# Two to three extra wide products in each unit step of the first stretch of a graph-attention and transformer kernel

## The chip, the cores and the metric

The kernel runs on one core of one Trainium2 chip. The metric is the device time of one execution in microseconds (us), as the median of several runs. [...]

## The reference

Four batch elements (B = 4) of 256 tokens with 256 features pass through two layers; this is the reference without its setup:

```python
x = x + gat_twice(ctx_512, adj=layernorm(x))    # two graph-attention layers, 8 heads of 32
x = x + ffn(layernorm(x))                       # attention (16 query, 4 key heads of 128) and 8 experts, 2 per token

# one graph-attention layer of one batch element, h = head
feat = einsum('nf,hfo->hno', x, W)
e = leaky_relu(attn_self[:, :, None] + attn_neigh[:, None, :], 0.2) + MASK_VAL * (1.0 - adj)
out = elu(softmax(e) @ feat + b)
```

In this reference adj is not a matrix of zeros and ones, but the layer norm of x, so that the mask is computed for each batch element. The second stage is a root-mean-square norm, attention with rotary position and a causal mask, a projection, and experts that are weighted by the two largest gates of each token.

## The kernel before, in words

Four engines and the DMA queue run one program. Each engine's instructions are written out step by step from one list, PLAN (48 steps a round). Its first loop, **the first stretch**, has 48 steps. In step s stand the graph attention of batch 0 at step s, `gat(0, s)`, that of batch 1 six steps behind, `gat(1, s - 6)` (BEHIND = 6), and `prep(0, s)`, which norms batch 0 for the second stage. Then follow four rounds of 48 steps, one for each batch element, in which the second stage of one batch element (`tail`) runs beside the graph attention of the batch element two further on. Within an engine the order is fixed; between engines semaphores order the work.

A graph-attention layer of one batch element has eight **units** (two heads and 128 queries each). A unit's way through the engines, with the line of each piece:

- TensorE L468: the sums of self and neighbour terms of two heads, a product of 512 columns (`zb<-pair_r,pair_l`; the second batch's buffers are lent from others, so its rows read `bank<-v_sb,pT`)
- ScalarE (ACT) L685: copies it to zs
- VectorE (DVE) L949: leaky relu, into lr; L958, one step later: adds the mask and takes the extreme of each row (gmn)
- GpSimd (POOL) L794: shifts by that extreme (`tt<-tt,gmn`; in the second batch `qT<-qT,gmn`)
- TensorE L476: four transposes (TRANS_LAG = 4 steps after L468); ScalarE L690: exponential; TensorE L487: eight short products with the features (PV_LAG = 5), in rows of the page x8 records.

Layer 0 has its units of batch 0 in steps 5 to 12, layer 1 in steps 28 to 35 (UNIT_AT); for batch 1 each is six steps later. So L476 of batch 0 stands in steps 9 to 16 and of batch 1 in steps 15 to 22, and in layer 1 in steps 32 to 39 and 38 to 45. L487 stands one step after each. Between the layers, steps 17 to 27, stand the ends of layer 0 (DVE L965 to L975, transposes L495 in step 20, DVE copy L988), and the start of layer 1: products L444 in step 22, transposes L452 and products L458 in step 24, and pairs built by ScalarE (L678) and by GpSimd (L786) in step 26; batch 1 has them six steps later, its pairs in step 32. VectorE also multiplies layer 1's weights with its attention vectors in steps 14 and 15 (`apply_terms`, L1194 and L1195). In step 44 VectorE and GpSimd norm the new x of batch 0 (L905 to L894, then GpSimd L772 to L776), in step 46 VectorE writes hn (L1001), and in step 47 TensorE transposes it (L505).

At the end of step s of the first stretch TensorE also runs `keep_clock(WAKE.get(s, 0))` (L649): that many products of 128 x 512 columns in bf16 (L637), of the identity with a repeat of the identity. Their result goes to bank 4, which nothing reads in the first stretch; they wait for no semaphore and set none. The table WAKE (lines 82 and 83) is all that says how many stand in which step.

Of the kernel before, what the change touches and what calls it, by code (L numbers as in the profile page):

```python
# [78 lines left out]
SET, SEQ, XS = (0, 1, 0, 0), (0, 0, 1, 2), 3  # L79
BEHIND = 6  # L80
TERMS1_AT, ROPE_AT = (14, 15), (25, 26, 27)
WAKE = {2: 3, 4: 2, 6: 3, 7: 3, 8: 14, 25: 3, 26: 3, 27: 3, 28: 4, 29: 4, 30: 10, 47: 10}
WAKE.update({s: 1 for s in tuple(range(9, 25)) + tuple(range(31, 47))})

TERMS_AT = (1, 22)
PARTS_AT = (2, 24)
# [89 lines left out]
def block_program(nc, x, ctxT, w0, w1, gat_rows, norm_cols, qk_rows, wqkv, wo, wgate, wgu, wd, consts, spread, out):  # L176
    ctx = ExitStack()
    with ctx:
# [249 lines left out]
        def _(pe):  # L428
# [205 lines left out]
            def keep_clock(n):  # L634

                for _ in range(n):
                    pe.matmul(bank[BANKS - 1][:, :], identb[:, :], identb[:, :].unsqueeze(1).broadcast_to([P, 4, P]), start=True, stop=True)  # L637
# [3 lines left out]
            for what, b, s in PLAN:  # L641
# [4 lines left out]
                elif what == "prep":  # L646
                    prep(b, s)
                    if b == 0:
                        keep_clock(WAKE.get(s, 0))  # L649
                else:  # L650
# [642 lines left out]
```

How the kernel before makes its waits and increments, by code:

```python
        def filled(eng, b, w):  # L356
            k, i = PLACE[w]
            eng.wait_ge(full[k], b * FILLS[k] + i + 1)
# [1 line left out]
        def emptied(eng, b, w):  # L361
            k, i = PLACE[w]
            eng.wait_ge(free[k], b * FILLS[k] + i + 2)
# [19 lines left out]
        @block.sync  # L384
# [1 line left out]
            def load_inputs(b):  # L386
                i, q = SET[b], SEQ[b]
                if q:
                    sp.wait_ge(c_used[i], q)
                sp.dma_start(cin[i], ctxT[b]).then_inc(in_c[i], 16)
                if q:
                    sp.wait_ge(x_used[i], q)
                sp.dma_start(xin[i], x[b].rearrange("(t p) d -> p t d", p=P)).then_inc(in_x[i], 16)
# [1 line left out]
            def store(b):  # L395
                for t in range(T):
                    sp.wait_ge(y_ready, b * T + t + 1)
                    sp.dma_start(out[b][t * P:(t + 1) * P, :], yo[:, t, :]).then_inc(out_free, 16)
# [15 lines left out]
            sp.dma_start(wo_sb[:, :, :], wo.rearrange("(h p) n -> p h n", p=P)).then_inc(in_o, 16)  # L414
            sp.dma_start(wgate_sb[:, :, :], wgate.rearrange("(k p) n -> p k n", p=P)).then_inc(in_gu, 16)
            for m in range(2):
                sp.dma_start(wgu_sb[:, m, :, :], wgu[m].rearrange("(k p) n -> p k n", p=P)).then_inc(in_gu, 16)
            sp.dma_start(wd_sb[:, :, :], wd.rearrange("(j p) n -> p j n", p=P)).then_inc(in_d, 16)
            for b in range(2, B):
                load_inputs(b)
            for b in range(B):
                store(b)
            sp.wait_ge(out_free, 16 * T * (B + 1))
```

## Time and profile before

| what | value |
|---|---|
| median of 3 runs | 693.23 us (693.15 to 696.1) |
| the profiled execution's own time | 689.64 us |
| its span, first to last instruction | 687.8 us |
| mean granted clock over the span | 0.916 |
| TensorE busy (PE) | 640.0 us, 93% of the span |
| VectorE (DVE), ScalarE (ACT), GpSimd (POOL) busy | 434.1, 269.3, 294.3 us |

A busy TensorE is not one at its peak: a product counts as busy from its start to its modelled end, at either clock. The first stretch ends at about 160 us, with the first products of the second stage (L559 at 160.54). Times in the rows below are from the span's start.

### The profile page before, as it was taken

How to read it: one execution, taken by the hardware profiler on the slowest of the kernel's cores; microseconds unless marked ns; L12 is line 12 of the kernel's file. 1: busy time of each engine (PE TensorE's matmuls, PEld its weight loads, DVE VectorE, ACT ScalarE, POOL GpSimd, SP SyncE). 2: the span in 40 equal slices, each digit the busy share in tenths (PEclk: the TensorE clock that was granted, in tenths of full speed). 3: DMA queues.
4: the chain of work that ended last, by engine and by line, in shares of the span. 5: the costliest groups of instructions: out<-in, count | busy, mean ns of one | idle time of the engine just before them, and what ended most of it. 6: DMA issues, size and time to landing. Idle time of an engine off the chain costs nothing.

```text
span 687.8 us, 10285 instructions
## 1 busy us (share of the span) xinstructions
PE 640.0 (93%) x3234; PEld 468.0 (68%) x3234; DVE 434.1 (63%) x1279; ACT 269.3 (39%) x653; POOL 294.3 (43%) x588
## 2 busy tenths in 40 slices
PE   4899987999979999998979999998999998999998
PEld 1478945884558778973658779764677874576786
DVE  5695367546985738768975648856563564675363
ACT  2433135323646633305557534214671113575020
POOL 1362129233886425026885424057851015873000
PEclk9955597558999999999989999999999999999999
DMA  8910000000000000000000000000000000000000
GB/s 272 386 48 1 1 0 1 1 15 1 5 1 1 1 0 1 2 24 8 1 1 2 1 0 2 0 16 0 1 1 1 1 1 16 1 1 1 0 1 16
DMA packets 8729, 14.41 MB, mean 21 GB/s; under 512 B 908, under 2 KB 7372, under 8 KB 8420
## 3 DMA queue, kind: packets, MB, share of 16 engines
q1 hardware_dynamic: 8676, 13.76, 5.8%
q8 instruction: 27, 0.44, 0.3%
q14 instruction: 26, 0.21, 0.1%
HBM read 12.70 MB, written 1.05 MB: 20 GB/s over the span
## 4 chain that ended last, share of the span: by engine, by line
PE 68%; DVE 16%; POOL 5%; issue 5%; ACT 4%; DMA 1%; DVEq 0%; POOLq 0%; SPq 0%; ACTq 0%
PE bank L615 14%; PE bank L513 9%; PE ob L487 6%; PE bank L573 5%; PE bank L592 4%; PE bank L637 4%; PE bank L487 4%; PE tb L476 3%; PE bank L559 3%; PE bank L476 2%; DVE ssq L1023 2%; PE bank L588 2%; PE bank L584 2%; ACT prob L726 2%; DVE tt L958 2%
## 5 line engine op out<-in xcount | busy, mean ns | idle before, releaser
L559 PE MATMUL bank<-wqkv_sb,hT 128*128 128x512 f32 x192 | 90.6, 610 | 0.8 <-ACT v_sb L702 0.8
L836 POOL TENSOR_TENSOR m<-early,rope_s 128x256 f32<-128x256 f32 x80 | 73.2, 938 | 33.9 <-ACT early L707 33.4
L726 ACT ACTIVATE prob<-bank,sneg,rms 128x128 f32<-128x128 f32 (+1 forms) x128 | 64.0, 509 | 59.6 <-DVE sneg L1052 59.4
L513 PE MATMUL bank<-m,wgu_sb 128*128 128x128 f32 (+1 forms) x480 | 85.6, 329 | 0.9 <-DVE early L1099 0.8
L794 POOL TENSOR_SCALAR tt<-tt,gmn 128x256 f32<-128x256 f32 x96 | 60.6, 642 | 56.7 <-DVE gmn L958 56.4
L513 PEld LDWEIGHTS bank<-m,wgu_sb 128*128 128x128 f32 x480 | 70.9, 191 | 9.0 <-DVE early L1099 2.2
L852 POOL TENSOR_SCALAR prob<-prob,srcp 128x128 f32<-128x128 f32 (+1 forms) x128 | 53.5, 435 | 48.2 <-DVE srcp L1123 48.0
L573 PE MATMUL bank<-kT,qT 128*128 128x128 f32 (+1 forms) x256 | 61.4, 356 | 1.8 <-ACT prob L726 1.8
L615 PE MATMUL bank<-wo_sb,qT 128*128 128x256 f32 x256 | 59.0, 382 | 0.7 <-ACT qT L732 0.7
L559 PEld LDWEIGHTS bank<-wqkv_sb,hT 128*128 128x128 f32 x192 | 34.7, 193 | 35.8 <-issue 32.5
L487 PEld LDWEIGHTS ob<-feat,gpT 128*128 128x128 f32 x384 | 57.3, 227 | 0.3
L487 PE MATMUL ob<-feat,gpT 128*128 128x33 f32 x384 | 56.3, 296 | 0.0
L615 PEld LDWEIGHTS bank<-wo_sb,qT 128*128 128x128 f32 x256 | 47.5, 190 | 10.1 <-issue 4.4
L707 ACT ACTIVATE early<-bank 128x512 f32<-128x512 f32 x40 | 24.1, 602 | 74.9 <-PE bank L559 74.9
L1051 DVE TENSOR_REDUCE smx<-bank 128x2 f32<-128x512 f32 (+1 forms) x48 | 33.0, 687 | 29.2 <-PE bank L575 26.4
L949 DVE SCALAR_TENSOR_TENSOR lr<-zs 128x512 f32<-128x512 f32 x48 | 36.8, 767 | 21.9 <-ACT zs L685 20.8
L573 PEld LDWEIGHTS bank<-kT,qT 128*128 128x128 f32 x256 | 40.7, 195 | 14.1 <-issue 6.3
L958 DVE CUSTOM_DVE_ANT_0 tt<-lr,maskv 128x256 f32<-128x256 f32 x96 | 45.8, 512 | 1.6 <-issue 1.6
L685 ACT ACTIVATE zs<-zb 128x512 f32<-128x512 f32 x48 | 28.7, 598 | 45.7 <-PE zb L468 45.6
L1020 DVE TENSOR_TENSOR m<-early,rope_c 128x512 f32<-128x512 f32 x40 | 29.4, 735 | 19.7 <-ACT early L707 19.7
L615 PE MATMUL bank<-wd_sb,early 128*128 128x256 f32 x176 | 40.6, 384 | 0.0
L742 ACT ACTIVATE pT<-bank 128x256 f32<-128x256 f32 x44 | 16.9, 384 | 58.8 <-PE bank L513 46.3
(200 smaller groups left out, 1227.3 us busy)
## 6 DMA issues: line engine op xcount, KB each, us to landing
wqkv_sb<-wqkv_dram SPq DMA_DIRECT2D x1, 3072.0 KB, 12.5
wgu_sb<-wgu_dram SPq DMA_DIRECT2D x2, 1408.0 KB, 10.9
wo_sb<-wo_dram SPq DMA_DIRECT2D x1, 2048.0 KB, 17.9
wd_sb<-wd_dram SPq DMA_DIRECT2D x1, 1408.0 KB, 14.9
out_dram<-rows SPq DMA_DIRECT2D x8, 128.0 KB, 1.7
xin<-x_dram SPq DMA_DIRECT2D x3, 256.0 KB, 2.9
rows<-gat_rows_dram SPq DMA_DIRECT2D x2, 256.0 KB, 2.8
kT<-x_dram SPq DMA_DIRECT2D x1, 256.0 KB, 4.2
```

The lines of the kernel that those rows point to most:

```text
L476: mm = pe.transpose(tb[i][:, (h * T + m) * P:(h * T + m + 1) * P], tt[i][:, k % 3, h, m * P:(m + 1) * P], ident)
L487: mm = pe.matmul(ob[i][:, hh * FE:(hh + 1) * FE], gpT[i][:, k % 3, h, m, :], feat[i][:, m, hh, :], start=(m == 0), stop=(m == T - 1))
L513: mm = pe.matmul(ps[:, m * N + c0:m * N + c1], wgu_sb[:, m, k, n * P:(n + 1) * P], tokT[:, k, c0:c1], start=(k == 0), stop=(k == KT - 1))
L559: mm = pe.matmul(ps[:, :], hT[:, k, t * P:(t + 1) * P], wqkv_sb[:, k, c * G * HD:(c + 1) * G * HD], start=(k == 0), stop=(k == KT - 1))
L573: pe.matmul(ps[:, i * nk:(i + 1) * nk], qT[:, G * g + h, t * P:(t + 1) * P], kT[:, g, 0:nk], start=True, stop=False)
L615: mm = pe.matmul(bank_of(w)[:, 0:D], lhs[:, k, t * P:(t + 1) * P], rhs[:, k, :], start=(k == 0), stop=(k == end - 1))
L726: ins = act.activation(prob[:, n % 5, i * nk:(i + 1) * nk], ps[:, i * nk:(i + 1) * nk], ACT.Exp, bias=sneg[:, n, i:i + 1], scale=rq(g, t, ...
L794: ins = pool.tensor_scalar(tt[i][:, k % 3, h, :], tt[i][:, k % 3, h, :], -1.0, gmn[i][:, k % 3, h:h + 1], ALU.mult, ALU.add)
L836: ins = pool.tensor_tensor(dst[:, :, c, :], src[:, :, 1 - c, :], s_, ALU.mult)
L852: ins = pool.tensor_scalar(part_, part_, srcp[:, n, i:i + 1], 1.0, ALU.mult, ALU.mult)
L949: dve.scalar_tensor_tensor(lr[i][:, k % 2, :], zs[i][:, k % 2, :], 0.2, zs[i][:, k % 2, :], ALU.mult, ALU.min)\
L958: ins = dve.tensor_tensor_reduce(tt[i][:, k % 3, h, :], lr[i][:, k % 2, h * N:(h + 1) * N], maskv[i][:, t, :], 1.0, 3e38, ALU.add, ALU.min ...
```

## The change

The table of wide products by step, and nothing else. The steps that lose or gain:

| steps | before | now |
|---|---|---|
| 9 to 13 | 1 each | 3 each |
| 14 to 24 | 1 each | 2 each |
| 25, 26, 27 | 3 each | 4 each |
| 30 | 10 | 4 |
| 31 | 1 | 12 |
| 32 to 36 | 1 each | 3 each |
| 37 to 46 | 1 each | 2 each |

In all there are 143 products where there were 94. Steps 2 to 8, 28, 29 and 47 are unchanged.

```diff
-WAKE = {2: 3, 4: 2, 6: 3, 7: 3, 8: 14, 25: 3, 26: 3, 27: 3, 28: 4, 29: 4, 30: 10, 47: 10}
-WAKE.update({s: 1 for s in tuple(range(9, 25)) + tuple(range(31, 47))})
+WAKE = {2: 3, 4: 2, 6: 3, 7: 3, 8: 14, 25: 4, 26: 4, 27: 4, 28: 4, 29: 4, 30: 4, 31: 12, 47: 10}
+WAKE.update({s: 3 for s in (9, 10, 11, 12, 13, 32, 33, 34, 35, 36)})
+WAKE.update({s: 2 for s in tuple(range(14, 25)) + tuple(range(37, 47))})
```

The new table has one line more, so every line below it has a number higher by one in the changed kernel. Only TensorE's order differs. Steps 17 and 18 on TensorE, before (ob is batch 0, bank batch 1):

```order
L487 MATMUL ob<-feat,gpT 128x33 x4
L468 MATMUL bank<-v_sb,pT 128x512
L476 MATMUL bank<-cst,qT 128x128 x4
L487 MATMUL bank<-pT,prob 128x33 x4
L637 MATMUL bank<-identb 128x512
L468 MATMUL bank<-v_sb,pT 128x512
L476 MATMUL bank<-cst,qT 128x128 x4
L487 MATMUL bank<-pT,prob 128x33 x4
L637 MATMUL bank<-identb 128x512
```

The same steps now:

```order
L488 MATMUL ob<-feat,gpT 128x33 x4
L469 MATMUL bank<-v_sb,pT 128x512
L477 MATMUL bank<-cst,qT 128x128 x4
L488 MATMUL bank<-pT,prob 128x33 x4
L638 MATMUL bank<-identb 128x512 x2
L469 MATMUL bank<-v_sb,pT 128x512
L477 MATMUL bank<-cst,qT 128x128 x4
L488 MATMUL bank<-pT,prob 128x33 x4
L638 MATMUL bank<-identb 128x512 x2
```

One product more stands at the end of each step, behind the unit's own work and ahead of the next step's; nothing has changed places. Steps 30 to 32 on TensorE, from batch 0's third unit of layer 1, before:

```order
L468 MATMUL zb<-pair_r,pair_l 128x512
L452 MATMUL bank<-identb,parts 48x128 x2
L458 MATMUL bank<-w1x,kT 128x256 x4
L637 MATMUL bank<-identb 128x512 x10
L468 MATMUL zb<-pair_r,pair_l 128x512
L637 MATMUL bank<-identb 128x512
L468 MATMUL zb<-pair_r,pair_l 128x512
L476 MATMUL tb<-cst,tt 128x128 x4
L637 MATMUL bank<-identb 128x512
```

And now:

```order
L469 MATMUL zb<-pair_r,pair_l 128x512
L453 MATMUL bank<-identb,parts 48x128 x2
L459 MATMUL bank<-w1x,kT 128x256 x4
L638 MATMUL bank<-identb 128x512 x4
L469 MATMUL zb<-pair_r,pair_l 128x512
L638 MATMUL bank<-identb 128x512 x12
L469 MATMUL zb<-pair_r,pair_l 128x512
L477 MATMUL tb<-cst,tt 128x128 x4
L638 MATMUL bank<-identb 128x512 x3
```

The long run of products has moved behind the fourth unit's sums, so these start six products earlier and the fifth unit's five products later; the first transposes are followed by three products.

## Rows read from the trace of the kernel before

**Rows 1.** The page: chain that ended last (first 200 us, by line), and the granted clock.

```profile
PEclk9955597558999999999989999999999999999999
by line: PE bank L637 13.4%; PE bank L487 12.4%; PE ob L487 9.3%; PE bank L476 7.6%; issue 6.6%; PE tb L476 4.5%; PE bank L468 3.7%; DVE tt L958 3.2%; PE zb L458 2.9%; POOL v_sb L786 2.0%; PE bank L458 2.0%; DVE lr L949 1.9%; DVE ssq L1023 
```

**Rows 2.** Windows: start:end, length, busy us (count) by engine, PEclk, DMA, GB/s.

```profile
29.10:34.09 4.99, 3.87 (x25) 2.49 (x25) 3.73 (x13) 4.57 (x9) 2.39 (x4) 1.00 1.02 407
34.09:88.70 54.61, 54.61 (x223) 44.78 (x221) 31.06 (x99) 16.27 (x31) 19.43 (x31) 0.50 0.05 18
101.10:110.90 9.80, 8.31 (x52) 5.42 (x51) 7.81 (x25) 7.89 (x15) 7.51 (x8) 1.00 0.01 2
109.20:112.60 3.40, 1.78 (x13) 1.21 (x11) 3.40 (x8) 1.55 (x3) 3.40 (x4) 1.00 0.00 0
112.60:160.39 47.79, 45.56 (x187) 36.84 (x187) 24.07 (x80) 12.08 (x22) 17.47 (x37) 0.50 0.03 6
```

**Rows 3.** Timeline (start us, us, what) of TensorE, steps 35 and 36, layer 1.

```profile
108.86 0.66 PE L476 MATMUL tb<-cst,tt 128*128 128x128 f32 x4
109.36 0.98 PE L487 MATMUL ob<-feat,gpT 128*128 128x33 f32 x8
110.27 0.39 PE L468 MATMUL bank<-v_sb,pT 48*128 48x512 bf16 x1
110.59 0.39 PE L637 MATMUL bank<-identb 128*128 128x512 bf16 x1
113.39 1.12 PE L476 MATMUL tb<-cst,tt 128*128 128x128 f32 x4 [2.41 <-POOL tt L794]
```

**Rows 4.** Timeline of TensorE: two runs of ten wide products, and the end of the stretch.

```profile
98.53 2.32 PE L637 MATMUL bank<-identb 128*128 128x512 bf16 x10
...
154.36 1.11 PE L505 MATMUL tb<-cst,m 128*128 128x128 f32 x4 [1.44 <-DVE m L1001]
155.27 4.47 PE L637 MATMUL bank<-identb 128*128 128x512 bf16 x10
```

**Rows 5.** Timeline of TensorE (steps 10, 11, 18), and GpSimd's shifts for steps 17, 18.

```profile
30.85 0.63 PE L476 MATMUL tb<-cst,tt 128*128 128x128 f32 x4 [0.24 <-ACT gpT L690]
...
33.20 0.39 PE L468 MATMUL zb<-pair_r,pair_l 48*128 48x512 bf16 x1 [0.69 <-ACT zs L685]
...
64.30 1.12 PE L476 MATMUL bank<-cst,qT 128*128 128x128 f32 x4
...
50.91 0.97 POOL L794 TENSOR_SCALAR qT<-qT,gmn 128x256 f32<-128x256 f32 x2 [2.69 <-DVE gmn L958]
54.38 0.94 POOL L794 TENSOR_SCALAR qT<-qT,gmn 128x256 f32<-128x256 f32 x2 [2.49 <-DVE gmn L958]
```

**Rows 6.** Windows, as in rows 2.

```profile
37.90:54.20 16.30, 16.30 (x69) 13.45 (x68) 15.42 (x48) 6.69 (x12) 9.75 (x12) 0.50 0.00 0
64.30:87.17 22.87, 22.87 (x98) 20.49 (x98) 6.98 (x24) 3.89 (x7) 4.06 (x8) 0.50 0.00 1
33.20:64.30 31.10, 30.91 (x126) 24.43 (x126) 24.42 (x75) 11.78 (x21) 16.26 (x24) 0.51 0.12 42
114.64:147.12 32.48, 32.48 (x140) 27.72 (x139) 19.53 (x65) 10.97 (x20) 10.59 (x20) 0.50 0.03 9
113.39:152.91 39.52, 39.52 (x169) 33.94 (x169) 19.88 (x67) 11.67 (x21) 16.06 (x36) 0.50 0.03 7
```

**Rows 7.** Timeline: TensorE's wait in step 28, then GpSimd's pairs in step 32.

```profile
93.03 1.04 PE L444 MATMUL bank<-w1x,kT 128*128 128x16 f32 x8 [1.80 <-DVE kT L988]
...
106.14 5.16 POOL L786 TENSOR_SCALAR v_sb<-pT,cst 48x256 bf16<-48x256 bf16 x4
```

**Rows 8.** Timeline: the last links before L505, on GpSimd and VectorE.

```profile
150.66 0.20 POOL L776 TENSOR_TENSOR ln_y<-ln_y,ln_a 128x4 f32<-128x4 f32 x1
...
144.29 0.29 DVE L974 TENSOR_SCALAR prob<-prob 128x256 f32<-128x256 f32 x1 [1.09 <-ACT prob L694]
...
153.57 0.73 DVE L1001 TENSOR_SCALAR m<-x,ln_mv,ln_y 128x256 f32<-128x256 f32 x2
```

## The prediction

> **What bounds the kernel now.** I read first the page's row of the granted clock: nearly every slice stands at 9 except two blocks of 5 in the first quarter [rows 1]. The chain of waits over the first 200 us is mostly TensorE, and its largest single line is L637, the wide products themselves, with 13.4% [rows 1]. The windows then give the two blocks: 34.09 to 88.70 and 112.60 to 160.39, at 0.50, which is 1.2 GHz, with TensorE busy for 54.61 of 54.61 and 45.56 of 47.79 us, and VectorE for 31.06 and 24.07 [rows 2]. So about 102 us of the first stretch are bound by TensorE at the lower level. At 2.4 GHz the same work would not be bound by it everywhere, and the question is where the others then take over.
>
> What TensorE did before each fall: from 29.10 to 34.09 it was busy 3.87 of 4.99 us, with one wide product a step; from 109.20 to 112.60 only 1.78 of 3.40, as it waited 2.41 us for a shift by GpSimd [rows 2, 3]. Between, from 101.10 to 110.90, the same kind of steps held 2.4 GHz while it was busy 8.31 of 9.80 [rows 2]. So the fall is tied to how little TensorE had to do, and more products in its waits are a plausible hold; they are no hold where the wait is longer than they are.
>
> **The prices.** A run of ten products took 2.32 us with the last of them 0.39 long: (2.32 - 0.39)/9 = 0.21 us each at 2.4 GHz; at 1.2 GHz (4.47 - 0.61)/9 = 0.43 [rows 3, 4]. A unit's transposes and short products take 0.50 + 0.91 us from start to start at 2.4 GHz, and its L468 0.32 [rows 3]. The change is 49 products: 10.5 us at the one price and 21 at the other, if none were hidden. No instruction of another engine and no DMA is moved, and no wait is added; what is queued behind the products is TensorE's next step, and behind that ScalarE's copy.
>
> **Part 1, steps 9 to 18, -9.0 us.** The two products more in each of steps 9 and 10 (0.84 us) lie in front of TensorE's waits for ScalarE, 0.24 us ahead of 30.85 and 0.69 ahead of 33.20 [rows 5], and cost nothing; if that cover were gone, 0.84. They fill these gaps, so I take the clock to hold there. What then bounds it? VectorE: from 37.90 to 54.20 it was busy 15.42 of 16.30 us, with batch 1's mask, two batches' units and the terms of layer 1, although TensorE ran at half rate [rows 6]. That work hardly waited for TensorE, so it gets no faster. Its products are GpSimd's shifts, and the one for batch 1's fourth unit ended at 54.38 + 0.94 = 55.32; TensorE's transposes of that unit (step 18) stood at 64.30 [rows 5]. At full rate TensorE would be there at 33.20 + 31.10/2 + 10 products (steps 11 to 17: three steps with two, four with one) x 0.21 = 50.9 [rows 6], 4.4 us before the shift. So the transposes move from 64.30 to 55.3, **-9.0**. The bound on the low side is no gain (the clock fell before); above, no more than this, since the shift does not move.
>
> **Part 2, steps 18 to 27, +2.6 us.** Those 4.4 us are waits, and most come last, as the shifts at 50.91 and 54.38 stand 3.47 us apart [rows 5] and step 17 has only 0.50 + 0.91 + 0.32 + 2 x 0.21 = 2.15 us of work in that time [rows 3]. That is 1.3 of 3.5 us idle, more than in the stretch ahead of the first fall (1.12 of 4.99). I take it that the clock falls there, at about 55 us. From 64.30 to the end of L458 at 87.17 TensorE ran 22.87 us at half rate without a gap [rows 6]; in steps 18 to 23 stand six products more, 6 x 0.43 = **+2.6**. The end of L458 comes 6.4 us earlier. The four more in steps 24 to 27 (0.9 to 1.7 us) end in front of the 1.80 us in which TensorE waits for VectorE's copy [rows 7], and cost nothing; without that cover, up to +1.7. Six long runs of products and L458 bring the clock back, as at 88.70.
>
> **Part 3, steps 28 to 36, 0 us.** Step 30 loses six and step 31 gains eleven, steps 32 to 35 gain eight: 13 x 0.21 = 2.7 us. They delay TensorE ahead of the 2.41 us for which it waits at 113.39 [rows 3]. That wait ends with GpSimd, which spent 5.16 us on batch 1's pairs just before [rows 7], and does not depend on the products. About half of the 2.7 us is taken up by shorter waits for ScalarE (9.80 - 8.31 = 1.5 us of them [rows 2]), so a wait of about 1.1 us should be left, and step 36 starts where it did. Bounds: -1 (the unit before is shifted earlier) and +1. With that wait halved, and three products a step on either side of it, I take the clock to hold, but this is the weakest step.
>
> **Part 4, steps 36 to 47, -13.0 us.** If it holds, TensorE needs 39.52/2 + 12 products x 0.21 = 22.3 us from 113.39, to 135.7, where it needed until 152.91 [rows 6]. But L505 then waits for a chain: VectorE's work from 114.64 to 147.12, 19.53 us busy [rows 6]; with the gaps it had when it was full (16.30/15.42, so 20.6), and 1.09 for ScalarE's exponential, that ends at 136.3; GpSimd's norm, from 147.12 to 150.66 + 0.20, is 3.7 us, and hn 0.8 until L505 [rows 4, 8]. L505 starts at 140.9 where it stood at 154.36, -13.5; with half a microsecond for waits, **-13.0**. The wait ahead of L505 grows from 1.44 to about 5 us, and the ten products behind it bring the clock back as now. Bounds: +5.2 (the clock falls in step 36: 12 x 0.43) and -13.5.
>
> **The sum:** -9.0 + 2.6 + 0 - 13.0 = -19.4. The profiled execution took 689.64 us, 1.84 more than its span; that is 3.6 less than the median of 693.23, so on the median the forecast is **673.8 us**. The later rounds have the same order and work, and I let them cost the same.
>
> **The rivals.**
> *The clock holds throughout.* Then part 2 is 22.87/2 + 6 x 0.21 + about 1.5 of waits for VectorE = 14.2 us, and L458 ends at 69.5, 17.7 earlier: -17.7 - 13.0 = -30.7, **662.5**. For it: VectorE's waits in step 17 could be shorter. Against it: the 1.3 of 3.5 us. [...]
>
> *It holds in layer 0 as forecast and falls at step 36*, where half the wait is left: -6.4 + 5.2 = -1.2, **692**. *It holds all through layer 0 and falls at step 36:* -17.7 + 5.2, **680.7**. *It falls early in layer 0 and holds in layer 1:* 16 products (steps 11 to 23) x 0.43 = +6.9, - 13.0, **687.1**.
>
> *The products hold nothing.* The clock falls where it fell, in step 11 and in step 36, and every product behind that is paid in full on a busy TensorE: 6.9 + 12 x 0.43 = +12.1, **705.3**. It decides if the granted clock is 0.50 by step 14. For it: the other lines of a step are short products and transposes, which the wide ones only add to. [...]
>
> **Chances.** Forecast 0.36; held throughout 0.20; fall at step 36 alone 0.16; layer 0 held and fall at step 36 0.10; early fall, layer 1 held 0.06; no hold 0.12. The measurement can tell about 0.5% (3.5 us), so 692 is mostly "the same": faster 0.36 + 0.20 + 0.10 + 0.06 + a third of 0.16 = 0.77, same 0.11, slower 0.12. The range runs from just under the rival that holds throughout, 661, to just over the fall at step 36, 693; outside lie the last rival and the tails. The forecast's own range is 669 to 678.
>
> **What would show it.** Right: PEclk 1.00 from about 27 to 55 us and from the start of layer 1 to about 140; L477 of batch 1's fourth unit at 55 to 56 us; VectorE above 90% busy until 54; L506 at 134 to 136 us of the span (154.36 - 19.4 = 135.0) with a wait of some 5 us; a wait of about 1 us for GpSimd in step 36. Wrong: the clock at 0.50 before 50 us, or VectorE's row from 37.90 shrinking with TensorE's faster pace, or a fall within a few microseconds of step 36.

## The result, and the profile after

The changed kernel took 672.0 us in the median of four runs (666.4 to 676.5) against 693.4 us (693.2 to 696.1): a ratio of 0.966, with a 95% interval of 0.957 to 0.974. The forecast was 673.8 us. The profiled execution took 668.76 us, 20.9 less than the one of before.

The page's heads, to be held against the granted clock of before [rows 1]:

```profile
span 667.0 us, 10383 instructions
PE 619.5 (93%) x3283; PEld 444.7 (67%) x3283; DVE 434.9 (65%) x1279; ACT 269.5 (40%) x653; POOL 297.7 (45%) x588
PEclk9988989689999999999899999998999999999999
```

The two blocks of 5 are gone, but not the dips. TensorE is busy for 20 us less with 49 products more, and the others are busy for as long as before. The "1.2 GHz" and "2.4 GHz" of the prediction and the expectations stand for 0.50 and 1.00 and are an estimate: a wide product, of 512 columns, took 0.43 us at 0.50 and 0.21 at 1.00 (prices from [rows 3, 4]), which is 1.2 and 2.4 columns a ns, and that a column takes one period of the clock no run shows. The forecast is worked out from the two prices, not from a frequency. The windows (start:end, length, busy us and count by engine, PEclk, DMA, GB/s), cut where the clock changed, say where; they answer to [rows 2]:

```profile
26.88:43.95 17.07, 14.72 (x88) 8.83 (x86) 13.33 (x44) 9.47 (x17) 9.68 (x13) 1.00 0.60 233
43.95:54.19 10.24, 9.70 (x39) 7.70 (x39) 9.46 (x27) 3.39 (x6) 5.06 (x9) 0.50 0.00 0
54.19:81.49 27.30, 25.28 (x178) 19.08 (x177) 17.91 (x59) 10.03 (x20) 8.54 (x14) 1.00 0.01 2
81.49:88.32 6.83, 6.83 (x18) 3.52 (x18) 3.83 (x15) 1.38 (x3) 1.89 (x4) 0.50 0.01 2
88.32:122.45 34.13, 32.18 (x216) 22.66 (x215) 27.66 (x87) 19.34 (x35) 24.40 (x32) 1.00 0.03 8
122.45:139.52 17.07, 16.06 (x60) 10.72 (x59) 6.68 (x21) 1.61 (x3) 5.12 (x15) 0.50 0.00 1
139.52:667.00 527.48, 499.07 (x2654) 365.38 (x2654) 340.13 (x966) 217.50 (x560) 237.06 (x490) 0.99 0.01 4
```

Of 102 us at a granted clock of 0.50, 34 are left (10.24 + 6.83 + 17.07), in three pieces. What follows the first stretch is as long as before: from L506 to the end 667.0 - 133.50 = 533.5 us, and 687.8 - 154.36 = 533.4. All that was won between these two executions was won in the first stretch. The same later rounds took from 530.0 to 541.0 us in the profiles of the experiments below, so what an edit did to the first stretch is read from marks and windows there rather than from a time alone. Marks are counted from the span's start; step 9 begins at 28.94 here and between 27.4 and 30.5 in the other profiles.

TensorE's timeline ahead of each fall, the marks of the forecast (step 18's transposes at 60.11, step 36's at 101.89, L459, L506), and the piece of VectorE that ended the first wait:

```profile
41.53 0.66 PE L477 MATMUL tb<-cst,tt 128*128 128x128 f32 x4 [0.29 <-POOL tt L795]
44.49 1.89 PE L488 MATMUL ob<-feat,gpT 128*128 128x33 f32 x8 [2.31 <-DVE rows L968]
...
60.11 0.65 PE L477 MATMUL bank<-cst,qT 128*128 128x128 f32 x4
...
71.42 1.99 PE L459 MATMUL zb<-w1x,gT 128*128 128x256 f32 x8
...
79.43 1.04 PE L445 MATMUL bank<-w1x,kT 128*128 128x16 f32 x8 [1.37 <-DVE kT L989]
...
101.89 0.60 PE L477 MATMUL tb<-cst,tt 128*128 128x128 f32 x4
...
105.64 1.05 PE L488 MATMUL ob<-feat,gpT 128*128 128x33 f32 x8 [0.82 <-DVE rows L968]
...
121.61 1.11 PE L488 MATMUL bank<-pT,prob 128*128 128x33 f32 x8 [0.84 <-DVE prob L968]
...
133.50 1.12 PE L506 MATMUL tb<-cst,m 128*128 128x128 f32 x4 [1.01 <-DVE m L1002]
...
43.92 0.42 DVE L968 TENSOR_TENSOR rows<-ob,gsum 128x256 f32<-128x256 f32 x1
```

What the reader is to see: each fall stands at a wait for VectorE, and the first is at one of which the prediction did not speak. In step 14 TensorE starts the second half of a layer's sums (L488) in the bank that VectorE is still to read for the first half (L966 to L968). At a granted 0.50 TensorE came later: in the kernel before VectorE's L967 ended at 44.62 and step 14's L487 began at 45.53, with no wait. At 1.00 it waits 2.31 us, and the clock falls at 43.95, shortly before that wait is over. It comes back at 54.19, in the middle of the steps that hold two units each, and stays up to the end of layer 0. The second wait, 1.37 us for VectorE's copy L989 in step 28, was there before (1.80 [rows 7]). The wait for GpSimd in step 36 (2.41 us [rows 3]) is gone. The transposes at 104.22, which an expectation below takes for step 36's, are step 37's.

### The profile page after: what moved, and what is told of

Read it like the earlier page. It is cut to its first block, busy times and chain, and to the rows that moved or that the text cites. A ratio compares the mean times of both kernels' runs of the same rounds, so it can differ in the third digit from the quotient of the medians.

```text
span 667.0 us, 10383 instructions
## 1 busy us (share of the span) xinstructions
PE 619.5 (93%) x3283; PEld 444.7 (67%) x3283; DVE 434.9 (65%) x1279; ACT 269.5 (40%) x653; POOL 297.7 (45%) x588
## 4 chain that ended last, share of the span: by engine, by line
PE 64%; DVE 20%; issue 6%; POOL 4%; ACT 4%; DMA 1%; DVEq 0%; POOLq 0%; SPq 0%; ACTq 0%
PE bank L616 14%; PE bank L514 10%; PE bank L574 5%; PE ob L488 4%; PE bank L593 4%; PE bank L638 4%; PE bank L560 3%; DVE tt L959 3%; PE tb L477 2%; DVE ssq L1024 2%; PE bank L589 2%; PE bank L585 2%; ACT prob L727 2%; PE bank L488 2%; DVE m L1021 2%
## 5 line engine op out<-in xcount | busy, mean ns | idle before, releaser
L795 POOL TENSOR_SCALAR tt<-tt,gmn 128x256 f32<-128x256 f32 x96 | 60.1, 636 | 59.6 <-DVE gmn L959 59.2
L488 PE MATMUL ob<-feat,gpT 128*128 128x33 f32 x384 | 49.1, 274 | 3.1 <-DVE rows L968 3.1
L488 PEld LDWEIGHTS ob<-feat,gpT 128*128 128x128 f32 x384 | 49.1, 199 | 3.9 <-issue 2.5
L686 ACT ACTIVATE zs<-zb 128x512 f32<-128x512 f32 x48 | 28.7, 598 | 47.9 <-PE zb L469 47.9
L638 PE MATMUL bank<-identb 128*128 128x512 bf16 x143 | 47.0, 454 | 0.0
```

Source lines behind the costliest of these rows:

```text
L488: mm = pe.matmul(ob[i][:, hh * FE:(hh + 1) * FE], gpT[i][:, k % 3, h, m, :], feat[i][:, m, hh, :], start=(m == 0), stop=(m == T - 1))
L795: ins = pool.tensor_scalar(tt[i][:, k % 3, h, :], tt[i][:, k % 3, h, :], -1.0, gmn[i][:, k % 3, h:h + 1], ALU.mult, ALU.add)
```

## The experiments

**The two layers apart.** The table of before with the new numbers in one layer alone:

```diff
-WAKE.update({s: 1 for s in tuple(range(9, 25)) + tuple(range(31, 47))})
+WAKE.update({s: 3 if s < 14 else 2 for s in range(9, 25)})
+WAKE.update({s: 1 for s in range(31, 47)})
```

> Only steps 9 to 24 have the new numbers of products; steps 25 to 46 stand as before. Theory (each layer's gain comes from its own products, through the clock): layer 0 as in the changed kernel, so L459's products in step 24 end near 73 us (87.2 before); layer 1 as before, so the clock falls at the transposes that wait for GpSimd in step 36. The time is then about 693.4 - 13.8 = 680. Rival (the gains are one: layer 1 keeps the clock only because layer 0 left it high, or the other way round): within 3 us of 672, or of 693.

Measured: 679.8 us, a ratio of 0.984 (0.974 to 0.993).

```diff
+WAKE = {2: 3, 4: 2, 6: 3, 7: 3, 8: 14, 25: 4, 26: 4, 27: 4, 28: 4, 29: 4, 30: 4, 31: 12, 47: 10}
+WAKE.update({s: 1 for s in range(9, 25)})
+WAKE.update({s: 3 if s < 37 else 2 for s in range(32, 47)})
```

> Only steps 25 to 46 have the new numbers; steps 9 to 24 stand as before. Theory: layer 0 as before (clock 0.50 from about 34 to 88 us), and from there to L506 7 to 12 us less than before, so 681 to 686. Rival (gains are one): within 3 us of 672 or of 693.

Measured: 679.9 us, 0.981 (0.975 to 0.986), with the clock at 0.50 from 32.29 to 86.90, as in the kernel before. By these ratios the two gains, 1.65% and 1.93%, add up to 3.6%, and both together won 3.4%, but each is known to about one per cent only. By the medians (14.3 and 14.2 us under the 694.1 of their session) they add up to more than the 21.4 us of the change, so the times alone don't settle it. The marks do. The first of the two ends layer 0 at 71.93, from a step 9 that begins 1.5 us earlier than the changed kernel's, which ends it at 73.41 (87.17 before). From the end of layer 0 to L506 the second takes 59.9 us and the changed kernel 60.1 (67.2 before). So each layer's gain comes from its own products. In the first of the two the clock fell already at 97.11, in step 35, not in step 36 as expected, and layer 1 took 69.6 us. The kernel before had the same waits of 0.37 and 0.69 us for ScalarE in steps 32 and 34 and held 1.00 through them.

**The single products left out of the kernel before.**

```diff
-WAKE.update({s: 1 for s in tuple(range(9, 25)) + tuple(range(31, 47))})
```

> The 32 single products of steps 9 to 24 and 31 to 46 are left out of the kernel before, the other 62 stay. Theory (a product costs 0.43 us where TensorE is busy at 1.2 GHz, and one a step hardly holds the clock): about 25 products less in busy half-rate stretches, -11 us, and up to +5 us for the stretch from 101 to 112 us that held 2.4 GHz: 682 to 688. Rival (one a step is what kept the clock up there, and the stretches behind it): 693 or more.

Measured: 689.0 us, 0.992 (0.988 to 0.996): 1 us above the expected range, and less than 1% under the kernel before. So one product a step was on balance worth nothing, or a small loss. That the gain lies in the number, and not in having products at all, fits this and the result; the price of a single product in each stretch is not shown apart.

**The wait in step 14 taken away.** The second half of the sums of the first two batches gets a bank that is idle in the first stretch:

```diff
+        def out_of(b, t):
+            return bank[3] if b < 2 and t == 1 else ob[SET[b]]
...
-                            pe.wait_ge(o_free[i], q * 2 * T + l * T + t + 1)
+                            pe.wait_ge(o_free[i], q * 2 * T + l * T + (1 if b < 2 else t + 1))
+                            if b < 2 and t == 1 and (b, l) != (0, 0):
+                                pe.wait_ge(o_free[1 - i], (l + b) * T + 1)
...
-                                mm = pe.matmul(ob[i][:, hh * FE:(hh + 1) * FE], gpT[i][:, k % 3, h, m, :], feat[i][:, m, hh, :],
+                                mm = pe.matmul(out_of(b, t)[:, hh * FE:(hh + 1) * FE], gpT[i][:, k % 3, h, m, :], feat[i][:, m, hh, :],
```

> The changed kernel with a bank of its own for the second half of the queries' sums (L488) of the first two batches, so that TensorE doesn't wait for VectorE's read of the first half (2.31 us in step 14, 0.82 in step 37, 0.84 in step 43). Theory (that wait brought the clock down at 43.95 us): 1.00 from 27 to at least 50 us, the transposes of batch 1's fourth unit at 55 to 57 us (60.11 in the changed kernel), and 666 to 670 in all. Rival (the clock falls there for want of products, with or without the wait): 0.50 from about 44 us again, and 670 to 674.

Measured: 666.5 us, 0.962 (0.956 to 0.967). The interval overlaps with that of the change, so the time alone would settle nothing; the windows and TensorE's timeline do:

```profile
25.93:56.65 30.72, 27.32 (x181) 18.88 (x179) 26.67 (x82) 16.08 (x30) 18.10 (x24) 1.00 0.37 143
56.65:77.13 20.48, 20.22 (x84) 17.19 (x85) 8.01 (x28) 2.81 (x6) 5.17 (x8) 0.50 0.00 0
77.13:131.75 54.62, 47.94 (x308) 32.61 (x306) 42.27 (x136) 25.67 (x47) 32.10 (x52) 1.00 0.02 6
```

```profile
52.66 0.39 PE L472 MATMUL bank<-v_sb,pT 48*128 48x512 bf16 x1 [0.39 <-ACT qT L691]
54.67 0.66 PE L480 MATMUL bank<-cst,qT 128*128 128x128 f32 x4 [1.62 <-POOL qT L800]
...
75.28 2.89 PE L462 MATMUL zb<-w1x,gT 128*128 128x256 f32 x8
...
131.87 1.11 PE L511 MATMUL tb<-cst,m 128*128 128x128 f32 x4 [4.02 <-DVE m L1007]
```

The fall at 44 us is gone, and the forecast's own picture appears: batch 1's fourth unit is transposed at 54.67 (forecast 55.3), after a wait for GpSimd, the clock falls 2 us later, and the rest of layer 0 runs at 0.50 almost to the end of L462 at 78.2 (forecast 80.8). That end is 4.8 us later than in the changed kernel's profile, although one wait fewer stands ahead of it: there a fall early, among the steps with two units, was made good at 54.19, while the one at 56.65 was not until the long products of step 24 (at 77.13). This kernel gains its time back in layer 1, where the clock held to 131.75. The wait and this fall go together throughout: the six profiled executions that waited 2.31 us in step 14 all fell within 0.9 us of the end of the wait, and the four with the bank of its own all held there.

**The waits in steps 17 and 18 filled as well,** by eight products more:

```diff
+WAKE.update({17: 8, 18: 4})
```

> As the kernel with a bank of its own (666.5 us), and step 17 with 8 products and step 18 with 4, where there TensorE waited 0.39 and 1.62 us for ScalarE and GpSimd before the clock fell at 56.65 us. Theory (those waits brought it down, and products that fill them cost nothing): 1.00 from 26 us to the end of layer 0, L462's products of step 24 end at 69 to 71 us (78.2 there), and 658 to 662 in all. Rival (the fall is not tied to these waits, or the products delay the chain behind them): 0.50 from about 57 us again, and the eight products more cost up to 2 us: 666 to 669.

Measured: 660.9 us, 0.956 (0.948 to 0.963), with one window, and TensorE's timeline:

```profile
28.40:120.56 92.16, 86.33 (x575) 61.05 (x573) 76.04 (x242) 44.39 (x82) 53.21 (x76) 1.00 0.10 38
```

```profile
56.05 0.66 PE L481 MATMUL bank<-cst,qT 128*128 128x128 f32 x4 [0.77 <-POOL qT L801]
...
75.89 1.04 PE L449 MATMUL bank<-w1x,kT 128*128 128x16 f32 x8 [1.37 <-DVE kT L995]
...
123.67 1.11 PE L512 MATMUL tb<-cst,m 128*128 128x128 f32 x4 [4.00 <-DVE m L1008]
```

The wait for GpSimd is down to 0.77 us and the fall behind it gone: the rival that holds throughout exists, but in layer 0 a wait had to be taken away and two filled to have it. Its forecast was 662.5 us, with the transposes L505 30.7 us earlier, at 123.7; here they (L512) stand at 123.67. The clock held through the wait of 1.37 us in step 28 too.

**The wait in step 28 taken away.** VectorE makes its rotary tables earlier, so that its copy L989 no longer stands behind them:

```diff
-TERMS1_AT, ROPE_AT = (14, 15), (25, 26, 27)
+TERMS1_AT, ROPE_AT = (14, 15), (21, 23, 25)
```

> The changed kernel with VectorE's rotary tables in steps 21, 23 and 25 in place of 25 to 27, so that its copy (L989) no longer stands behind them when TensorE waits for it in step 28 (1.37 us at 79.43, with the clock at 0.50 from 81.49 to 88.32). Theory (that wait brought the clock down at 81.49): TensorE waits under 0.5 us in step 28, the clock holds from 54 to over 100 us, and step 36's transposes come 4 to 6 us earlier than 104.22: 665 to 669. Rival (the fall comes from the small products of L445 and the few columns of step 28, not from the wait): 0.50 again near 81 us, and at most 1.4 us won.

Measured: 656.7, 668.0, 680.3 and 693.8 us. The profile is of the first of them:

```profile
42.90:53.14 10.24, 10.00 (x40) 8.01 (x41) 9.14 (x27) 3.40 (x6) 5.06 (x8) 0.50 0.00 0
53.14:124.82 71.68, 66.17 (x447) 47.96 (x447) 54.07 (x175) 32.35 (x59) 39.23 (x63) 1.00 0.02 5
```

In it the wait in step 28 is gone and with it the fall, as the theory had it. But the wait alone does not bring the clock down: the two kernels above with the bank of their own held through the same 1.37 us, and the kernel before through 1.80. Of the nine profiled executions that waited there six fell and three held; none of the four without the wait fell. The time can't be given: four runs of one program lie 37 us apart. So it was run once more:

> The changed kernel with early rotary tables once more (656.7 to 693.8 us in four executions). Theory: the wait of 2.31 us in step 14 is in every execution; where the clock falls there and doesn't come back in the steps of two units, the rest of layer 0 runs at 1.2 GHz. So this execution shows either a return near 53 us and about 657, or none before step 24 and 665 to 670. Rival: a fall in layer 1 makes the slow ones.

Measured: 658.5 us, with the fall at 44.80 and the return at 55.04. That is the theory's first case; what the run of 693.8 us did was not profiled and stays open.

**All three together.**

> Own bank, filled steps 17 and 18, and the early rotary tables together. Theory (three separate falls, each tied to one wait): 1.00 from 26 us to the wait ahead of L511, 656 to 660. Rival (a fall that is avoided comes at another wait a little later): no better than the better one of the kernel with filled steps alone and the kernel with its own bank (666.5).

Measured: 654.9 us, 0.947 (0.941 to 0.954), better than expected, and the four runs lie within 1.1 us. One window holds from the first rise to the wait ahead of L512:

```profile
27.70:123.27 95.57, 87.49 (x581) 61.66 (x580) 77.51 (x245) 44.55 (x82) 55.67 (x83) 1.00 0.11 41
```

This is the best version of the study, with the narrowest spread. Not all waits are gone: four of 0.72 to 0.97 us stand in the window, and the clock held through them. What the early tables add to the filled steps is not shown: L512 stands at 123.16 here and at 123.67 there, and 6.5 of the 7.1 us between the two profiled executions lie behind it, in rounds that are the same in both.

**Fewer products in that version.**

```diff
+WAKE.update({s: 1 for s in tuple(range(19, 25)) + tuple(range(37, 47))})
```

> The kernel with its own bank, filled steps 17 and 18 and early rotary tables (654.9 us), with one product a step in place of two in steps 19 to 24 and 37 to 46, 16 fewer. Theory (once the clock is up and the waits are filled, the second product a step only buys safety: at 2.4 GHz 0.21 us each, where TensorE bounds): the clock holds, and 652 to 655 us. Rival (the second product is what holds the clock in these steps): the clock falls in step 19 to 24 or 37 to 46, and 660 or more, with a wide spread.

Measured: 659.7 us (656.5 to 662.0), 0.949 (0.944 to 0.955); the clock fell in layer 1:

```profile
27.17:105.67 78.50, 75.08 (x490) 52.18 (x488) 65.35 (x204) 39.67 (x73) 47.15 (x62) 1.00 0.13 49
105.67:129.57 23.90, 22.46 (x93) 17.52 (x92) 13.97 (x47) 4.69 (x10) 10.59 (x23) 0.50 0.04 12
```

The theory fell here, and the rival came true: with one product a step the clock fell in layer 1. It did so with no wait above 0.21 us in layer 1 ahead of it, so a fall needs no long wait where the steps hold less. In layer 0's last steps one was enough in this execution. The medians differ by 4.8 us and the intervals overlap; the row is what tells of the fall. Its cost in the first stretch was small, as the wait ahead of L513 shrank from 4.01 to 1.44 us: L513 starts at 124.75, against 123.16, and the rest of the 7.0 us between the two profiled executions lies in the later rounds.

**The long run of products back in step 30.**

```diff
-WAKE = {2: 3, 4: 2, 6: 3, 7: 3, 8: 14, 25: 4, 26: 4, 27: 4, 28: 4, 29: 4, 30: 4, 31: 12, 47: 10}
+WAKE = {2: 3, 4: 2, 6: 3, 7: 3, 8: 14, 25: 4, 26: 4, 27: 4, 28: 4, 29: 4, 30: 10, 47: 10}
+WAKE[31] = 1
```

> The changed kernel with the long run of products back where it stood: 10 in step 30 and 1 in step 31, in place of 4 and 12. Theory (the place of the run only decides how early TensorE comes to the wait for GpSimd in step 36): TensorE waits 0.5 to 1.5 us in step 36, the clock stays up or falls there, and the time is that of the changed kernel within 3 us, or 5 to 8 more where it falls. Rival (the run of 12 is what keeps the clock up in steps 32 to 36): 0.50 from about step 34, and 5 to 8 us more in every run.

Measured: 668.4 us, 0.967 (0.958 to 0.977), with 1.13 us of waiting for GpSimd in step 36 and the clock at 1.00 from 88.39 to 129.35. The place of the run is worth nothing that these times can tell; the added products of steps 32 to 36 suffice for the clock in this execution. The wait in step 36 does hang on the place. GpSimd's pairs and the shifts behind them, in the changed kernel and then here:

```profile
95.61 3.57 POOL L787 TENSOR_SCALAR v_sb<-pT,cst 48x256 bf16<-48x256 bf16 x4
99.18 1.78 POOL L795 TENSOR_SCALAR tt<-tt,gmn 128x256 f32<-128x256 f32 x2
...
95.81 5.01 POOL L788 TENSOR_SCALAR v_sb<-pT,cst 48x256 bf16<-48x256 bf16 x4
100.81 1.77 POOL L796 TENSOR_SCALAR tt<-tt,gmn 128x256 f32<-128x256 f32 x2
```

In the changed kernel the pairs took 3.57 us and the shift for step 36 was done at 100.96, ahead of TensorE; here they took 5.01, as before the change (5.16 [rows 7]), and it was done at 102.58. Why the pairs were shorter no run shows.

**The changed kernel once more.**

> The changed kernel once more, for the profile of another execution. Theory (its waits are the same each time, and whether one of them brings the clock down depends on where the clock's own rhythm stands): the same waits of 2.31 us in step 14 and 1.37 in step 28, falls at one or both of them, and 664 to 678 us. Rival (the falls stand at fixed steps): falls within 2 us of 43.95, 81.49 and 122.45 again, and the same time within 2 us of 668.8.

Measured: 674.9 us. Windows, and the wait ahead of the first fall:

```profile
46.90:74.21 27.31, 27.31 (x113) 21.68 (x112) 16.65 (x53) 7.47 (x13) 8.36 (x16) 0.50 0.01 1
74.21:91.28 17.07, 15.06 (x99) 10.52 (x97) 9.53 (x32) 5.56 (x11) 2.28 (x4) 1.00 0.00 0
91.28:98.10 6.82, 6.82 (x18) 3.62 (x18) 3.79 (x14) 1.47 (x3) 1.88 (x4) 0.50 0.01 2
132.24:145.89 13.65, 12.64 (x51) 9.24 (x51) 6.59 (x21) 1.61 (x3) 5.01 (x15) 0.50 0.01 1
```

```profile
46.01 1.07 PE L488 MATMUL ob<-feat,gpT 128*128 128x33 f32 x8 [2.31 <-DVE rows L968]
...
65.79 1.11 PE L477 MATMUL bank<-cst,qT 128*128 128x128 f32 x4
```

The wait is the same 2.31 us to the hundredth, 1.52 us later in the span. The clock fell behind it, but this time it did not come back among the two-unit steps, only at 74.21. The other two falls, at 91.28 and 132.24, stand behind the same two waits as in the first profile, in steps 28 and 43. Layer 0 ends at 83.14 in place of 73.41, and of these 9.7 us 8.2 come with the 17 us longer stay at 0.50 behind the first fall; the rest was there ahead of it. The later rounds took 3.5 us less here, so the two executions differ by 6.2 us. That the clock has a rhythm of its own was a guess of the expectation. What the windows show of it: the stretches at 0.50 that are given here lasted 6.83, 10.24, 13.65, 17.07, 20.48, 23.90 and 27.31 us, and the two of before 54.61 and 47.79 [rows 2], each within 0.02 us of a multiple of 3.413. What sets that step no run shows.

## Why the prediction was right, and which steps of it were not

The change is faster by its clock, as forecast, and the sum was near: -19.4 us against -20.9. Its steps were much less so. From the marks of the two profiled executions:

| part | forecast | measured | from |
|---|---|---|---|
| 1, to step 18's transposes | -9.0 | -4.2 | 64.30 to 60.11 |
| 2, to the end of L459 | +2.6 | -9.6 | 87.17 to 73.41, less part 1 |
| 3, to step 36's transposes | 0 | +2.3 | 113.39 to 101.89, less the above |
| 4, to L506 | -13.0 | -9.4 | 154.36 to 133.50, less the above |

**Part 1** failed in "so I take the clock to hold there". The waits for ScalarE that were filled were not the only ones on the way: TensorE's wait for VectorE to empty the bank of sums does not show in the rows of before, since at 0.50 TensorE came late. So the sign that the prediction had named for being wrong, 0.50 before 50 us, came. The bound itself was sound: VectorE was full from 37.62 to 53.93 again (15.63 of 16.31 us busy, against 15.42 of 16.30 [rows 6]), and with the wait taken away the transposes stood at 54.67, which is 56.2 when step 9 is taken to begin where it did before (27.61 there, 29.10 before); 55.3 was forecast.

**Part 2** failed with it. The clock did not fall at 55 us; it rose at 54.19 after the early fall, and steps 18 to 24 ran at 1.00. The mechanism that was forecast is real, as the own bank shows (fall at 56.65 behind a wait for GpSimd), but an earlier fall had taken its place. The second execution of the same kernel, which stayed at 0.50 to 74.21, is nearer to the forecast: its fourth unit's transposes stood at 65.79, and the end of L459 came at 83.1 us, with a start of these steps that was 1.5 us later.

**Part 3** was right that the products delay nothing, but not in its clock. The wait for GpSimd, which was said not to depend on the products, went altogether, where 1.1 us had been forecast. What it missed is the fall at 81.49 behind the 1.37 us in step 28, a wait that the prediction had named as cover for four products and not as a risk. From the end of layer 0 to step 36's transposes it took 28.5 us; the two kernels that had this wait and kept the clock took 25.2 and 25.3 (26.2 before). So the fall cost some 3.3 us, and without it the part would have been about -1.0.

**Part 4** was right in kind and 3.6 us too large: the clock did hold past step 36, the weakest step, but fell at 122.45, behind 0.84 us in step 43 for the same read of the bank of sums. So L506 waited 1.01 us and not 5. That this wait is what brings the clock down is not shown: it fell behind 0.83 to 0.84 us in three profiled executions and held through 0.87 to 0.94 us in three others. The chain was sound: from step 36's transposes to L506 28.0 us had been forecast, and where the clock held to the end it took 28.5 to 28.7 (own bank, filled steps, early tables, all three), with 4.02 us of waiting in the first of these. With the fall it took 31.6.

Four errors of +4.8, -12.2, +2.3 and +3.6 us thus left -1.5: that the sum came out so near is luck. The large ones cancelled because the clock came back at 54.19; in the second execution, in which it came back at 74.21, the end of layer 0 lay 9.7 us later. What was no luck is the direction and the cause: the added products of each layer gave that layer its gain. Of the rivals, "the products hold nothing" is out. "Held throughout" was not this kernel, but it is what the kernel with filled steps does, at 660.9 us where 662.5 had been forecast.

In these traces a fall takes no long wait: the first of before, at 34.09, came behind 0.24 and 0.69 us [rows 5], the own bank's behind 0.39 and 1.62 us, the one at 122.45 behind 0.84 us, and the one with fewer products behind no more than 0.21.

## What to carry to other kernels

Filling TensorE's waits with products can pay where its clock is the bound (20.9 us between the profiled executions here), but price it by the waits that the higher clock brings to light (2.31 us in step 14): look for each buffer that another engine empties, and ask when TensorE would come to it at the price of the higher clock (0.21 us a product here, where it was 0.43). One wait that is left can stand ahead of many microseconds at the lower clock (10.24 us and 27.31 us behind the 2.31 us of step 14), so take the waits away or fill them one by one, and judge by the spread of the runs beside the median. A wait in front of a fall is not yet its cause: look for an execution that held through the same wait. A forecast that is right in its sum can be wrong in each term; marks along the trace show that.

## What the runs showed of the hardware that had not been expected

The same program, with the same waits, held different clocks in different executions: the changed kernel came back to 1.00 at 54.19 us in one and at 74.21 in another, after a fall behind the same 2.31 us. The kernel with early rotary tables took from 656.7 to 693.8 us. What sets this apart is not in the order of the program, and no run here shows it. One thing stands beside it: in the five executions that came back after 10.24 us the fall stood 0.15 to 0.58 us ahead of the start of L488, and in the one that took 27.31 us 0.89 us behind it.

Taking a wait away did not always help: with the wait in step 14 gone, layer 0 ended later than in the changed kernel's first profile (78.2 against 73.4 us), as the clock now stood at 0.50 for 20.48 us from 56.65, behind the densest steps, and not for 10.24 us from 43.95, among them. It was earlier than in the second profile (83.1 us).
